# Second expert loop scatters weighted rows in token order, combine loads them densely, and DVE takes each step's normalisation first

## The chip, the cores and the metric

The kernel runs on one core of a Trainium2 chip. The metric is the device time of one execution in microseconds, the median of the runs shown. The engines are PE (TensorE), DVE (VectorE), ACT (ScalarE), POOL (GpSimd) and SP (SyncE, which here only issues DMAs).

## The reference, cut to what matters

Two layers over N = 4096 tokens of D = 256 numbers: a mixer, a first mixture of experts (16 experts, four for each token), an attention, and a second mixture of experts. The change touches the last of these:

```python
p = softmax(x @ Wr + br)                    # 16 experts
w, idx = top_k(p, 2);  w = w / max(sum(w), 1e-9)
for e in range(16):
    h = gelu(layernorm(x @ W1[e] + b1[e], g1[e], be1[e]))
    y += comb[:, e] * (h @ W2[e] + b2[e])   # comb: w at the two experts of a token, else 0
out = layernorm(x + y)
```

Everything is float32 in and out.

## The kernel before, in words

**Layout.** Token p*32 + i lies on partition p, so `x` is [128, NT = 32, 256] in SBUF. `network` (L2736) runs the stages one after the other, each in a block of its own whose end is a barrier of all engines. The last three are `dispatch`, `experts1` and `combine`.

**`dispatch` (L1103 to L1290)** works out, from the logits, which token goes into which slot. Every expert gets whole tiles of 128 slots, `SLOTS1` = 2*32 + 16 = 80 tiles in all. DVE takes the softmax and then, twice, the largest of the 16 probabilities and its place by maximum, comparison, multiplication by a falling ramp, maximum and comparison (L1189 to L1195). The 0/1 mask of the chosen experts goes through two PE products (`pW`, `pN`) that count; a scan turns the counts into positions, the positions into slots (`slot_of`). Then 32 steps turn the table round: DVE makes one-hot rows `oh_lo` (128x256) and `oh_hi` (128x160), ACT scales the latter by the token number (`oh_hw`), and PE adds two products a step into `pI` (L1280), out of which DVE writes `slot_tok` (L1266), the token of each slot. The number of the expert of each tile is packed, six to a word, into `tile_exp`.

**`experts1` (L2547 to L2712)** runs 80 steps, one tile of 128 slots each, in a pipeline that `steps` (L433) writes out: the first and last steps unrolled, the middle as a hardware loop over 8 steps. In step s:
- POOL gathers the rows of tile s from `x3_d` into `e_xg` (L2584, ring of 8), after a copy of four columns of `slot_tok` (L2581) every fourth step, and takes the power -1/2 of the variance of tile s-6 (L2590);
- PE transposes tile s (`pX`, L2619), multiplies tile s-1 by W1 (`pH`, L2628), transposes the normalised tile s-3 (`pHT`, L2637) and multiplies tile s-4 by W2 (`pY`, L2645);
- ACT moves `pX` to `xT` (L2661) and takes the gelu of `pHT` (L2672);
- DVE adds b1 (`hb`, L2693), takes statistics (L2695, L2697) and the variance plus epsilon (L2698) of tile s-1, normalises tile s-2 (`hn`, L2705) and adds b2 to `pY` of tile s-4 (`yo`, L2712);
- SP stores `yo` in slot order to `y_d` (L2600).

`pX`, `pH`, `pHT`, `pY`, `hb`, `hn`, `yo` have two buffers each. The expert of a tile is read by `Experts` (L660): an engine's sequencer loads a word of `tile_exp` into a register (`value_load`, L673), twice in 8 steps on each of PE, ACT and DVE. `Chain` (L33) is a run of instructions of one engine of which each waits for the one before; `hold` (L60) only raises a semaphore.

**`combine` (L1573)** with K = 2 takes one tile of 128 tokens a step: POOL gathers the two rows of each token from `y_d` (L1641, one gather for each of two experts), DVE adds them to x with the weights `slot_w` as scalars (L1739), takes statistics (L1753, L1757) and normalises (L1683), POOL takes the power -1/2 for four tiles at once (L1648), SP stores each tile (128 KB).

**`dispatch0` (L850), `experts0` (L706) and `combine0` (L1305)** are the same three stages of the first mixture, written in another way. `dispatch0` ranks by MAX8 (the eight largest) and MATCH_REPLACE, and stores the weights beside the rows in `x1_d`, whose rows are 272 long. `experts0` gathers rows of 272, and DVE copies the weight of the tile's expert into `wcol` (L833). `combine0` takes its inverse root on DVE by an integer estimate and three Newton steps (L1388 to L1394). `y_d` holds 160 tiles of 128 rows here.

Of the kernel before, what the change touches and what calls it, by code (L numbers as in the profile page):

```python
# [659 lines left out]
class Experts:  # L660
# [7 lines left out]
    def __init__(self, eng, T, n):  # L668
        self.eng, self.words, self.n, self.loaded = eng, T["tile_exp"], n // 8, {}

    def load(self, h, i):
        if not isinstance(h, int) or h <= self.n:
            self.loaded[i] = self.eng.value_load(self.words[0:1, bass.ds(h * 2 + i, 1)], min_val=0,  # L673
                                                 max_val=E_ ** self.IN - 1)
# [428 lines left out]
def dispatch(nc, T, K, n_tiles, sigmoid, tok_id, pre):  # L1103
    with ExitStack() as ctx:
        sb = lambda name, shape, dt=F32: ctx.enter_context(nc.sbuf_tensor(pre + name, shape, dt))
        sem = lambda name: ctx.enter_context(nc.semaphore(pre + name))
        TE = [P, NT, E_]
        score = sb("score", TE)
        work = sb("work", TE)
        cand = sb("cand", TE)  # L1110
        oh = [sb(f"oh{k}", TE) for k in range(K)]
        top = sb("top", [P, NT])
        wsum = sb("wsum", [P, NT])
        mask = sb("mask", TE, F16)
# [12 lines left out]
        pos_hi = sb("pos_hi", [P, NT, K], I32)
        lo = sb("lo", [P, NT, K], F16)
        hi = sb("hi", [P, NT, K], F16)
        before = sb("before", [P, n_tiles, E_])  # L1130
        texp = sb("texp", [P, n_tiles])
        padded = sb("padded", [1, n_tiles + 16])[:, :]
        word = sb("word", [1, n_tiles // 8 + 1, 2])[:, :, :]
        oh_lo = [sb(f"oh_lo{i}", [P, P, K], F16) for i in range(4)]
        oh_hi, oh_hw = ([sb(f"{nm}{i}", [P, n_tiles, K], F16) for i in range(4)] for nm in ("oh_hi", "oh_hw"))
        c32, c16 = T["c32"], T["c16"]
        rev, thr, iota = c32["rev"], c32["thr"], c32["iota"]
        io4, tri, one16 = c16["iota"], c16["tri"], c16["ones"]
        slot_w = T["slot_w"]

        dve_own, sig, mask_done, counted = sem("dve_own"), sem("sig"), sem("mask_done"), sem("counted")
        cent_done, exp_done = sem("cent_done"), sem("exp_done")
        lo_done, hi_done, hw_done = sem("lo_done"), sem("hi_done"), sem("hw_done")
        hot_used, inv_done = sem("hot_used"), sem("inv_done")

        bcE = lambda ap: ap.unsqueeze(2).broadcast_to(TE)
        bcT = lambda ap: ap.unsqueeze(1).broadcast_to(TE)

        with ExitStack() as pctx, nc.Block() as block:
            pW, pN, pI = (pctx.enter_context(nc.psum_tensor(pre + nm, [P, 512], F32)) for nm in ("pW", "pN", "pI"))  # L1150

            @block.scalar
            def _(act):
                act.sem_inc(hw_done, 4)
                if sigmoid:
                    act.activation(score[:, :, :], T["logits"][:, :, :], ACT.Sigmoid).then_inc(exp_done, 1)
                else:
                    act.wait_ge(cent_done, 1)
                    act.activation(work[:, :, :], cand[:, :, :], ACT.Exp).then_inc(exp_done, 1)

                def body(t, h, q, on):
                    act.wait_ge(hi_done, t + 1)
                    act.wait_ge(hot_used, t + 1)
                    hold(act, T)
                    act.activation(oh_hw[q][:, :, :], oh_hi[q][:, :, :], ACT.Identity,
                                   scale=tok_id[:, bass.ds(t, 1)]).then_inc(hw_done, 1)
                steps(act, NT, 0, 4, body)

            @block.vector
            def _(dve):  # L1170
                own = Chain(dve, dve_own)
                tt = lambda out, a, b, op: own.step(dve.tensor_tensor(out, a, b, op))
                if sigmoid:
                    dve.wait_ge(exp_done, 1)
                    tt(work[:, :, :], score[:, :, :], bcT(T["route_b"][:, :]), ALU.add)
                else:

                    lg = T["logits"]
                    tt(lg[:, :, :], lg[:, :, :], bcT(T["route_b"][:, :]), ALU.add)
                    own.step(dve.tensor_reduce(top[:, :], lg[:, :, :], AX.X, ALU.max))  # L1180
                    dve.tensor_tensor(cand[:, :, :], lg[:, :, :], bcE(top[:, :]), ALU.subtract).then_inc(cent_done, 1)
                    dve.wait_ge(exp_done, 1)
                    own.step(dve.tensor_reduce(wsum[:, :], work[:, :, :], AX.X, ALU.add))
                    own.step(dve.reciprocal(wsum[:, :], wsum[:, :]))
                    tt(score[:, :, :], work[:, :, :], bcE(wsum[:, :]), ALU.mult)
                    own.step(dve.tensor_copy(work[:, :, :], score[:, :, :]))

                for k in range(K):
                    own.step(dve.tensor_reduce(top[:, :], work[:, :, :], AX.X, ALU.max))  # L1189
                    tt(cand[:, :, :], work[:, :, :], bcE(top[:, :]), ALU.is_equal)  # L1190
                    tt(cand[:, :, :], cand[:, :, :], bcT(rev), ALU.mult)
                    own.step(dve.tensor_reduce(top[:, :], cand[:, :, :], AX.X, ALU.max))
                    tt(oh[k][:, :, :], bcT(rev), bcE(top[:, :]), ALU.is_equal)
                    if k < K - 1:
                        own.step(dve.scalar_tensor_tensor(out=work[:, :, :], in0=oh[k][:, :, :], scalar=-1e30,  # L1195
                                                          in1=work[:, :, :], op0=ALU.mult, op1=ALU.add))
                for k in range(1, K):
                    src = oh[0] if k <= 1 else cand
                    if k == K - 1:
                        dve.tensor_tensor(mask[:, :, :], src[:, :, :], oh[k][:, :, :], ALU.add).then_inc(mask_done, 1)  # L1200
                    else:
                        tt(cand[:, :, :], src[:, :, :], oh[k][:, :, :], ALU.add)

                dve.wait_ge(mask_done, 1)
                for k in range(K):
                    tt(cand[:, :, :], oh[k][:, :, :], score[:, :, :], ALU.mult)
                    own.step(dve.tensor_reduce(slot_w[:, :, k], cand[:, :, :], AX.X, ALU.add))
                own.step(dve.tensor_reduce(wsum[:, :], slot_w[:, :, 0:K], AX.X, ALU.add))
                if not sigmoid:
                    own.step(dve.tensor_scalar(wsum[:, :], wsum[:, :], 1e-9, None, ALU.max))  # L1210
                own.step(dve.reciprocal(wsum[:, :], wsum[:, :]))
                if sigmoid:
                    own.step(dve.tensor_scalar(wsum[:, :], wsum[:, :], 2.5, None, ALU.mult))
# [55 lines left out]
            def _(pe):  # L1269
# [14 lines left out]
                for q in range(4):  # L1284
                    add(q, q, first=q == 0)
# [1612 lines left out]
```

## Time and profile before

| | |
|---|---|
| median of 3 runs | 1463.5 us (1463.03 to 1464.21) |
| profiled execution | 1464.7 us, span 1462.9 us, mean granted TensorE clock 0.874 |
| busy share of the span | PE 76%, PEld 49%, DVE 64%, ACT 36%, POOL 42% |
| instructions | PE 4579, DVE 2572, ACT 1277, POOL 668 |
| `dispatch` of the second mixture | from about 1091 us of the span |
| `experts1` | from 1141 us |
| `combine` of the second mixture | from 1356 us to the end |

A row of the timeline has the start, the length, the engine, line and operation, the tile written and those read, a count, and in brackets the idle time of the engine before it with what ended it. PEld is PE's weight load. An engine's name with a q (DVEq) is its sequencer: register work, which is not counted as busy.

### The profile page before, as it was taken

The numbers are of one execution on the slowest core, as the hardware profiler recorded it, in microseconds if no ns is written. First come the engines' busy times: TensorE is split into PE (matmuls) and PEld (weight loads), VectorE is DVE, ScalarE is ACT, GpSimd is POOL, SyncE is SP. The second block draws the span as 40 slices with busy tenths as digits, with TensorE's granted clock in tenths as the row PEclk, the third lists the DMA queues.
The fourth block names the chain that finished last, engine by engine and source line by source line (L and its number), as shares of the span: only waits on it lengthen the run. The fifth ranks groups of instructions, "written<-read, shape, count | busy, mean of one in ns | idle before, by whom it ended". The sixth has DMA issues, their size and how long they took to land. (4 is left out here: it accounts for less than half of the span.)

```text
span 1462.9 us, 24289 instructions
## 1 busy us (share of the span) xinstructions
PE 1117.0 (76%) x4579; PEld 723.7 (49%) x4580; DVE 930.5 (64%) x2572; ACT 520.0 (36%) x1277; POOL 610.0 (42%) x668
## 2 busy tenths in 40 slices
PE   7999938967899999967788979774961799999000
PEld 3434317954578778754343434332740577776000
DVE  4667646747644444425798867394769577777465
ACT  3554445423545555531222210002641444444000
POOL 0000021101355555527777254083530566664675
PEclk9999968968699999988898999877985799999555
DMA  5000030146155555555444230401660233333343
GB/s 190 1 0 0 0 117 29 46 133 218 47 159 158 155 154 156 154 148 190 128 137 127 61 70 6 131 0 29 184 225 35 71 106 103 102 104 83 100 129 122
DMA packets 118331, 150.19 MB, mean 103 GB/s; under 512 B 33693, under 2 KB 101629, under 8 KB 117261
## 3 DMA queue, kind: packets, MB, share of 16 engines
q1 hardware_dynamic: 98316, 93.95, 19.9%
q0 software_dynamic: 19968, 55.73, 14.4%
q8 instruction: 17, 0.28, 0.1%
q14 instruction: 30, 0.24, 0.1%
HBM read 101.83 MB, written 47.79 MB: 102 GB/s over the span
## 5 line engine op out<-in xcount | busy, mean ns | idle before, releaser
L735 POOL DMA_INDIRECT e_xg<-x_d,slot_tok x144 | 136.2, 946 | 136.7 <-DVE e_wcol L833 100.0
L772 PE MATMUL e_pH<-R,e_xT 128*128 x576 | 152.0, 387 | 7.7 <-issue 6.8
L1353 POOL DMA_INDIRECT R<-y_d,slot_of x128 | 125.1, 977 | 61.5 <-issue 37.2
L772 PEld LDWEIGHTS e_pH<-R,e_xT 128*128 128x128 f32 x576 | 99.4, 193 | 20.0 <-issue 12.1
L2672 ACT ACTIVATE e_hT<-e_pHT,be,g 128x128 f32<-128x128 f32 x160 | 64.6, 454 | 94.9 <-PE e_pHT L2637 94.8
L838 DVE TENSOR_TENSOR e_hh<-e_sg,e_pH 128x128 f32<-128x128 f32 x144 | 41.5, 288 | 88.4 <-ACT e_sg L802 88.4
L828 DVE COPY e_xT<-e_pX 128x256 f32<-128x256 f32 x144 | 61.1, 424 | 52.5 <-PE e_pX L761 50.8
L2584 POOL DMA_INDIRECT e_xg<-x_d,e_ix x80 | 80.2, 1002 | 28.0 <-POOL e_ix L2581 16.5
L427 POOL TENSOR_TENSOR mx_y_rs<-mx_y_var,half 128x32 f32<-128x32 f32 x1 | 5.4, 5435 | 206.6 <-DVE mx_y_var L418 206.6
L2628 PE MATMUL e_pH<-R,e_xT 128*128 x320 | 85.6, 391 | 6.9 <-ACT e_xT L2661 6.2
L786 PE MATMUL e_pY<-R,e_hT 128*128 x288 | 87.6, 386 | 0.2
L2645 PE MATMUL e_pY<-R,e_hT 128*128 x320 | 85.4, 389 | 0.8 <-ACT e_hT L2672 0.6
L812 ACT ACTIVATE e_yo<-e_pY,e_wcol 128x256 f32<-128x256 f32 x144 | 68.3, 474 | 35.9 <-PE e_pY L786 17.3
L802 ACT ACTIVATE e_sg<-e_pH 128x128 f32<-128x128 f32 x144 | 39.9, 277 | 96.2 <-PE e_pH L772 96.2
L238 PE MATMUL mx_pA<-x,mx_w_in 128*128 x128 | 62.2, 643 | 14.2 <-ACT mx_work L306 8.0
L1641 POOL DMA_INDIRECT c_yg<-y_d,c_ix x64 | 63.2, 988 | 23.3 <-issue 16.2
L1519 PE MATMUL c_pQ<-w_qkv,c_lhs 128*128 128x512 f32 x128 | 71.5, 686 | 0.5 <-ACT c_lhs L1565 0.5
L2590 POOL TENSOR_TENSOR e_rs<-e_var,half 128x1 f32<-128x1 f32 x80 | 50.9, 636 | 45.6 <-DVE e_var L2698 45.0
L2628 PEld LDWEIGHTS e_pH<-R,e_xT 128*128 128x128 f32 x320 | 55.9, 195 | 14.1 <-issue 9.4
L2168 POOL TENSOR_TENSOR R<-w_qkv,x 128x256 f32<-128x256 f32 (+1 forms) x20 | 36.0, 1838 | 62.8 <-DVEq L2346 62.8
L514 PE MATMUL mx_pO<-mx_w_out,mx_xs 128*128 128x256 f32 x256 | 60.5, 393 | 1.3 <-DVE mx_xs L578 1.3
L761 PE MATMUL e_pX<-ident_sb,e_xg 128*128 128x128 f32 x288 | 56.1, 277 | 6.1 <-DMA e_xg<-x_d,slot_tok 6.1
(353 smaller groups left out, 2603.6 us busy)
## 6 DMA issues: line engine op xcount, KB each, us to landing
y_d<-e_yo SPq DMA_DIRECT2D x224, 128.0 KB, 1.7
R<-in_W SPq DMA_DIRECT2D x32, 256.0 KB, 2.7
x<-in_x SPq DMA_DIRECT2D x1, 4096.0 KB, 14.1
x_d<-mx_work SPq DMA_DIRECT2D x8, 512.0 KB, 3.0
x<-x_d SPq DMA_DIRECT2D x8, 512.0 KB, 8.3
R<-in_w13T SPq DMA_DIRECT2D x1, 4096.0 KB, 17.0
R<-in_rope SPq DMA_DIRECT2D x4, 1024.0 KB, 12.3
x_d<-c_xo SPq DMA_DIRECT2D x32, 128.0 KB, 2.4
```

The costliest lines, as they stand in the source:

```text
L238: mm = pe.matmul(ring[n % 2][:, :], w_in[:, k, m * P:(m + 1) * P], xin[:, k, bass.ds(b * L + g * 512, 512)], start=k == 0, stop=k == KD - 1)
L735: pool.indirect_dma_start(xg[t % 8][:, :], None, T["x1_d"], bass.IndirectOffsetOnAxis(ap=T["slot_tok"][:, t:t + 1], axis=0)).then_inc(x_in ...
L772: mm = pe.matmul(pH[r][:, 0:D], xT[r][:, k, :], w, start=k == 0, stop=k == KD - 1)
L786: pe.matmul(pY[r][:, 0:D], hT[r][:, :], w, start=True, stop=True).then_inc(y_full, 1)
L812: act.activation(yo[r][:, :], pY[r][:, 0:D], ACT.Identity, scale=wcol[(q - 3) % 8][:, :]).then_inc(y_done, 1)
L1353: pool.indirect_dma_start(yg[t % RING][:, k * D:(k + 1) * D], None, T["y_d"], bass.IndirectOffsetOnAxis(ap=T["slot_of"][:, t, k:k + 1], ax ...
L1519: mm = pe.matmul(pQ[u % 2][:, :], lhs[u % 2][:, k, :], w[:, k, 0:2 * D], start=False, stop=k == KD - 1)
L1641: pool.indirect_dma_start(yg[q % 4][:, k, :], None, T["y_d"], bass.IndirectOffsetOnAxis(ap=ix[q // 4][:, q % 4, k:k + 1], axis=0)).then_in ...
L2584: pool.indirect_dma_start(xg[q][:, :], None, T["x3_d"], bass.IndirectOffsetOnAxis(ap=ix[q // 4][:, q % 4:q % 4 + 1], axis=0)).then_inc(x_i ...
L2628: mm = pe.matmul(pH[r][:, 0:D], xT[r][:, k, :], row(w1[:, :, k, :], e), start=k == 0, stop=k == KD - 1)
L2645: mm = pe.matmul(pY[r][:, 0:D], hT[r][:, k, :], row(w2[:, :, k, :], e), start=k == 0, stop=k == KD - 1)
L2672: ins = act.activation(hT[r][:, k, :], pHT[r][:, k * P:(k + 1) * P], ACT.Gelu, scale=g1[:, k, bass.ds(e, 1)], bias=be1[:, k, bass.ds(e, 1)])
```

## The change

**`dispatch` becomes `dispatch1`**, written as `dispatch0` is. MAX8 and MATCH_REPLACE take the place of the two argmax passes. The normalised weights `comb` (128 x 32 x 16) are stored into columns 256 to 271 of `x3_d`, whose rows are now 272 long. The 32 one-hot steps are unrolled with rings of 8, and PE adds a third product a step into `pK`, which tells whether a slot's row is its token's first or second. From `pI` and `pK` DVE makes `slot_tok` and `slot_dst`, the row in `y_d` to which the result of each slot goes: row 80*128 + k*4096 + token, or a spare row for an empty slot. POOL splits b2 into three bf16 parts, which SP stores and loads as three rows.

**`experts1`** keeps its 80 steps. POOL, now unrolled, issues in each step one gather (rows of 272) and one indirect scatter of `yo` (of tile s-14) to `y_d`, and nothing else. PE puts b2 into `pY` by a bf16 product of three rows; `pHT` lags by 7 steps and `pY` by 9. ACT takes `xT`, gelu (tile s-8), and now moves `pY` to `yo` (tile s-10) scaled by `wcol`. DVE in a step: `hn` of tile s-6, `wcol` of tile s-4, `hb`, statistics of tile s-1. Its add of b2 and the variance of each step are gone, and the power on POOL; for each four tiles it takes an inverse root in 12 dependent instructions on 128x4, six behind the statistics of the fourth tile and six a step later. PE and DVE load two words for each half of the eight steps, four loads where there were two. `hb` has 8 buffers, `yo` 4.

**`combine` becomes `combine1`.** SP loads `y_d` densely, 16 DMAs of 512 KB (two for each of 8 groups of four tiles), into `y` in the buffer `R`. DVE adds twice for each group (128x1024), takes four statistics and a variance; POOL takes the power of four tiles; DVE makes the shift; ACT normalises tile by tile; SP stores 8 times 512 KB. b2 is no longer loaded to all partitions (2 MB less).

```diff
 class Experts:
-    def __init__(self, eng, T, n):
+    def __init__(self, eng, T, n, ago=0):
...
     def load(self, h, i):
-        if not isinstance(h, int) or h <= self.n:
+        h = h - self.ago
+        if not isinstance(h, int) or 0 <= h <= self.n:
...
-def dispatch(nc, T, K, n_tiles, sigmoid, tok_id, pre):
+def dispatch1(nc, T, W, pre):
...
+                for t in range(NT):
+                    own.mark(dve.max(top8[:, t, :], work[:, t, :]))
+                own.settle()
+                own.step(dve.memset(top8[:, :, K:8], FAR_BELOW))
+                for t in range(NT):
+                    own.mark(dve.match_replace(left[:, t, :], top8[:, t, :], work[:, t, :], -1e30))
+                own.settle()
+                dve.tensor_tensor(mask[:, :, :], left[:, :, 0:E_], work[:, :, 0:E_], ALU.not_equal).then_inc(mask_done, 1)
...
+                for t in range(NT):
+                    pe.wait_ge(lo_done, t + 1)
+                    pe.wait_ge(hw_done, t + 1)
+                    pe.matmul(pI[:, 0:n_tiles], oh_lo[t % RING][:, :, 0], oh_h[t % RING][:, 0, :, 0], start=t == 0, stop=False)
+                    pe.matmul(pI[:, 0:n_tiles], oh_lo[t % RING][:, :, 1], oh_h[t % RING][:, 0, :, 1],
+                              start=False, stop=t == NT - 1)
+                    mm = pe.matmul(pK[:, 0:n_tiles], oh_lo[t % RING][:, :, 1], oh_h[t % RING][:, 1, :, 1],
+                                   start=t == 0, stop=t == NT - 1)
...
 def experts1(nc, T, n, pre):
+    HB, YO, LAG = 8, 4, 14
...
+                for s in range(n + LAG):
+                    if s < n:
+                        if s >= 8:
+                            pool.wait_ge(w_done, s - 7)
+                        pool.indirect_dma_start(xg[s % 8][:, :], None, T["x3_d"],
+                                                bass.IndirectOffsetOnAxis(ap=T["slot_tok"][:, s:s + 1], axis=0)).then_inc(x_in[s % 8], 16)
+                    if s >= LAG:
+                        t = s - LAG
+                        pool.wait_ge(y_done, t + YO + 1)
+                        pool.indirect_dma_start(T["y_d"], bass.IndirectOffsetOnAxis(ap=T["slot_dst"][:, t:t + 1], axis=0),
+                                                yo[t % YO][:, :], None).then_inc(y_stored[t % YO], 16)
...
+                        pe.matmul(pY[r][:, 0:D], ones3[:, :], row(b2, e), start=True, stop=False)
...
+                    if on(10):
+                        t, r = s - 10, (q - 10) % 4
+                        act.wait_ge(y_full, t + 3)
+                        if not isinstance(t, int) or t >= YO:
+                            act.wait_ge(y_stored[r], (h * 2 + (q - 10) // 4) * 16)
+                        act.activation(yo[r][:, :], pY[r % 2][:, 0:D], ACT.Identity,
+                                       scale=wcol[(q - 10) % 8][:, :]).then_inc(y_done, 1)
...
+                new, old = Experts(dve, T, n), Experts(dve, T, n, 1)
+
+                def refine(own, j):
+                    own.step(dve.scalar_tensor_tensor(out=part[j][:, :], in0=rs[j][:, :], scalar=-0.5, in1=rs[j][:, :],
+                                                      op0=ALU.mult, op1=ALU.mult))
+                    own.step(dve.tensor_tensor(part[j][:, :], part[j][:, :], var[j][:, :], ALU.mult))
+                    own.mark(dve.scalar_tensor_tensor(out=rs[j][:, :], in0=part[j][:, :], scalar=1.5, in1=rs[j][:, :],
+                                                      op0=ALU.add, op1=ALU.mult))
...
                 def body(s, h, q, on):
+                    new.before(h, q)
+                    old.before(h, q)
+                    new.after(h, q)
+                    old.after(h, q)
+                    if on(6):
+                        t, r = s - 6, (q - 6) % 8
+                        dve.wait_ge(root_sem, (h * 2 + (q - 6) // 4 + 1) * 12)
                         dve.wait_ge(hT_full, t + 1)
+                        dve.tensor_scalar(hn[r % 2][:, :], hb[r][:, :], mv[:, r, 0:1], rs[r // 4][:, r % 4:r % 4 + 1],
                                           ALU.subtract, ALU.mult).then_inc(hn_done, 1)
                     if on(4):
+                        t, r = s - 4, (q - 4) % 8
+                        e = new.of(q, 4)
+                        if not isinstance(t, int) or t >= 8:
+                            dve.wait_ge(y_done, t + YO - 7)
+                        dve.wait_ge(xT_full, t + 1)
+                        hold(dve, T)
+                        dve.tensor_copy(wcol[r][:, :], xg[r][:, bass.ds(D + e, 1)]).then_inc(w_done, 1)
+                    if on(1):
+                        t, r = s - 1, (q - 1) % 8
...
+                        if r % 4 == 3:
+                            root_begun(Chain(dve, root_sem, h * 2 + (q - 4) // 4, 12), r // 4)
+                    if on(2) and q % 4 == 1:
+                        root_ended(Chain(dve, root_sem, h * 2 + (q - 5) // 4, 12), (q - 2) % 8 // 4)
...
+def combine1(nc, T, out_rows, pre):
...
+                for g in range(G4):
+                    t = slice(GT * g, GT * (g + 1))
+                    dve.wait_ge(y_in[g], 16 * K)
+                    own.step(dve.tensor_tensor(y[:, 0, t, :], y[:, 0, t, :], y[:, 1, t, :], ALU.add))
+                    own.step(dve.tensor_tensor(x[:, t, :], x[:, t, :], y[:, 0, t, :], ALU.add))
+                    if g > 0:
+                        shifts(g - 1)
+                    for i in range(GT):
+                        own.mark(dve.bn_stats(st[i % 2][:, :], x[:, GT * g + i, :]))
+                        own.settle()
+                        own.step(dve.bn_aggr(mv[:, GT * g + i, :], st[i % 2][:, :]))
+                    dve.tensor_scalar(var[:, t], mv[:, t, 1], EPS, None, ALU.add).then_inc(var_done, 1)
```

## Rows read from the trace of the kernel before

**Rows 1.** Chain of waits from 1140 us to the end, shares by line.

```profile
by line: POOL c_yg L1641 13.9%; issue 12.5%; POOL c_rs L1648 2.3%; DMA c_yg<-y_d,c_ix 0.9%; POOL c_ix L1636 0.6%; DMA out_x<-c_xo 0.5%; DVE c_sm L1739 0.3%; DVE c_xo L1683 0.3%; POOLq L63 0.2%; POOLq L441 0.1%; POOLq L1636 0.1%; POOLq L1638
```

**Rows 2.** Busy time of each engine by stretch: dispatch, expert loop, combine.

```profile
core 0: us, PE busy (x) PEld busy (x) DVE busy (x) ACT busy (x) POOL busy (x), PEclk, DMA share, GB/s
1091.00:1141.00 50.00, 10.92 (x66) 4.40 (x66) 43.38 (x122) 12.55 (x33) 0.00 (x0) 0.50 0.19 78
...
1200.00:1240.00 40.00, 37.39 (x192) 28.98 (x191) 30.04 (x96) 18.87 (x48) 26.66 (x36) 1.00 0.33 102
...
1356.00:1463.00 107.00, 0.00 (x0) 0.00 (x0) 62.37 (x168) 0.00 (x0) 73.45 (x80) 0.50 0.39 118
```

**Rows 3.** Timeline of DVE, one step of the loop and the period's ends.

```profile
1266.98 0.42 DVE L2693 TENSOR_TENSOR e_hb<-e_pH,b 128x256 f32<-128x256 f32 x1 [1.21 <-PE e_pH L2628]
1267.44 0.43 DVE L2695 BATCH_NORM_STATS2 e_st<-e_hb 128x6 f32<-128x256 f32 x1
1268.02 0.18 DVE L2697 BATCH_NORM_AGGREGATE e_mv<-e_st 128x2 f32<-128x6 f32 x1 [0.15 <-DVE e_st L2695]
...
1268.32 0.41 DVE L2705 TENSOR_SCALAR e_hn<-e_hb,e_mv,e_rs 128x256 f32<-128x256 f32 x1
1268.65 0.42 DVE L2712 TENSOR_TENSOR e_yo<-e_pY,b 128x256 f32<-128x256 f32 x1
1269.23 0.42 DVE L2693 TENSOR_TENSOR e_hb<-e_pH,b 128x256 f32<-128x256 f32 x1 [0.16 <-issue]
...
1271.44 0.41 DVE L2705 TENSOR_SCALAR e_hn<-e_hb,e_mv,e_rs 128x256 f32<-128x256 f32 x1 [0.80 <-POOL e_rs L2590]
...
1287.04 0.42 DVE L2693 TENSOR_TENSOR e_hb<-e_pH,b 128x256 f32<-128x256 f32 x1 [1.15 <-PE e_pH L2628]
```

**Rows 4.** Register loads of a word, by engine, durations min/median/max in ns.

```profile
L673 DVEq TENSOR_LOAD <-tile_exp x22: 300/306/318, 1141.6 to 1348.8; - x22
```

**Rows 5.** Timeline of DVE, first and last of twelve root instructions in combine0.

```profile
671.80 0.15 DVE L1388 TENSOR_SCALAR c_var<-c_mv 128x1 f32<-128x1 f32 x1
...
673.91 0.16 DVE L1394 SCALAR_TENSOR_TENSOR c_rs<-c_half_rs,c_rs 128x1 f32<-128x1 f32 x1
```

**Rows 6.** One line's instructions: the weight column in experts0, durations in ns.

```profile
L833 DVE COPY e_wcol<-e_xg x144: 143/154/156, 391.2 to 642.7; 128x1 f32 x144
```

**Rows 7.** Timeline: two gathers of combine, one behind the other.

```profile
1358.50 0.95 POOL L1641 DMA_INDIRECT c_yg<-y_d,c_ix  x1 [0.30 <-issue]
1359.76 0.94 POOL L1641 DMA_INDIRECT c_yg<-y_d,c_ix  x1 [0.30 <-issue]
```

**Rows 8.** Groups of instructions from 1200 to 1320 us: gathers of experts1.

```profile
L2584 POOL DMA_INDIRECT e_xg<-x_d,e_ix x48 | 48.2, 1004 | 16.4 <-POOL e_ix L2581 9.9 <-issue 6.5
```

**Rows 9.** DMA issues: KB each, us from issue to landing.

```profile
x<-x_d SPq DMA_DIRECT2D x8, 512.0 KB, 8.3
...
e_xg<-x_d,e_ix POOLq DMA_INDIRECT x80, 2.8
```

**Rows 10.** Timeline: dispatch's ends, ranking in dispatch0, fill and drain of experts1.

```profile
322.28 2.68 DVE L969 MAX8 d_top<-d_work 128x8 f32<-128x20 f32 x32
...
1091.66 0.69 DVE L1172 TENSOR_TENSOR logits<-logits,route_b 128x512 f32<-128x512 f32 x1 [6.36 <-PEq L2847]
...
1125.86 0.29 DVE L1259 TENSOR_TENSOR d_oh_lo<-c_sb,d_lo 128x256 f16<-128x256 f16 x1 [0.34 <-DVE d_hi L1254]
...
1142.22 1.06 POOL L2584 DMA_INDIRECT e_xg<-x_d,e_ix  x1 [0.85 <-POOL e_ix L2581]
...
1145.13 0.66 PE L2619 MATMUL e_pX<-ident_sb,e_xg 128*128 128x128 f32 x2 [5.01 <-DMA e_xg<-x_d,e_ix]
...
1346.71 0.42 DVE L2693 TENSOR_TENSOR e_hb<-e_pH,b 128x256 f32<-128x256 f32 x1 [0.61 <-PE e_pH L2628]
...
1356.12 0.19 POOL L1636 COPY c_ix<-slot_of 128x8 int32<-128x8 int32 x1 [7.24 <-PEq L1618]
```

**Rows 11.** Busy time by stretch where PE pauses: columns as in the second group.

```profile
670.00:740.00 70.00, 55.57 (x158) 26.50 (x156) 56.95 (x162) 13.03 (x29) 53.54 (x54) 0.90 0.40 116
```

More of the change, by code:

```diff
@@ L1170, in _ @@
             def _(dve):
-                own = Chain(dve, dve_own)
+                own = Chain(dve, own_sem)
                 tt = lambda out, a, b, op: own.step(dve.tensor_tensor(out, a, b, op))
[L1173 to L1196, printed above, removed]
@@ L1215, in _ @@
[L1215 to L1216 removed]
+                tt(lg[:, :, :], T["logits"][:, :, :], bcT(T["route_b"][:, :]), ALU.add)
+                own.step(dve.tensor_reduce(top[:, :], lg[:, :, :], AX.X, ALU.max))
+                dve.tensor_tensor(cent[:, :, :], lg[:, :, :], bcE(top[:, :]), ALU.subtract).then_inc(cent_done, 1)
+                own.mark(dve.memset(work[:, :, E_:PAD], FAR_BELOW))
+                own.mark(dve.memset(ones[:, :], 1.0))
@@ new lines, in _ @@
+                own.step(dve.scalar_tensor_tensor(out=place[:, :, :], in0=place[:, :, :], scalar=1.0, in1=mask[:, :, :],
+                                                  op0=ALU.add, op1=ALU.mult))
+                for t in range(NT):
+                    own.mark(dve.max(pos8[:, t, :], place[:, t, :]))
+                own.settle()
+                own.step(dve.tensor_scalar(slot_no[:, :, :], pos8[:, :, 0:K], -1.0, None, ALU.add))
+                own.mark(dve.tensor_scalar(pos_lo[:, :, :], slot_no[:, :, :], P - 1, None, ALU.bitwise_and))
@@ L1264, in _ @@
-                steps(dve, NT, 0, 4, body)
-                dve.wait_ge(inv_done, 1)
-                own.step(dve.tensor_scalar(T["slot_tok"][:, 0:n_tiles], pI[:, 0:n_tiles], float(MID_ID), None, ALU.add))
+                dve.wait_ge(inv_done, 1)
+                own.step(dve.tensor_scalar(above[:, :], pI[:, 0:n_tiles], 0.0, None, ALU.is_gt))
+                own.step(dve.scalar_tensor_tensor(out=tok[:, :], in0=above[:, :], scalar=-1.0, in1=pI[:, 0:n_tiles],
+                                                  op0=ALU.mult, op1=ALU.add))
@@ new lines, in _ @@
+                own.settle()
+                own.step(dve.scalar_tensor_tensor(out=T["slot_dst"][:, :], in0=spare[:, :], scalar=float(DST0), in1=dst[:, :],
+                                                  op0=ALU.add, op1=ALU.add))
+            @block.gpsimd
+            def _(pool):
+                part = [b2_parts[:, i, :] for i in range(3)]
+                own = Chain(pool, S("pool_own"))
+                pool.wait_ge(b2_in, 16)
+                own.step(pool.tensor_copy(part[0], b2[:, :]))
+                own.step(pool.tensor_tensor(b2_left[:, :], b2[:, :], part[0], ALU.subtract))
+                own.step(pool.tensor_copy(part[1], b2_left[:, :]))
+                own.step(pool.tensor_tensor(b2_left[:, :], b2_left[:, :], part[1], ALU.subtract))
+                pool.tensor_copy(part[2], b2_left[:, :]).then_inc(parts_done, 1)
@@ L1277, in add @@
+                for t in range(NT):
                     pe.wait_ge(lo_done, t + 1)
-                    pe.wait_ge(hw_done, t + 5)
-                    for k in range(K):
-                        mm = pe.matmul(pI[:, 0:n_tiles], oh_lo[q][:, :, k], oh_hw[q][:, :, k],
-                                       start=first and k == 0, stop=last and k == K - 1)
-                    mm.then_inc(inv_done if last else hot_used, 1)
-                for q in range(4):
-                    add(q, q, first=q == 0)
```

687 lines of the change are left out of this document (209 added, 478 removed).

## The prediction

> **What bounds the kernel now.** I read the chain of waits first, over the last 320 us only, since all that the change touches stands there. The gathers of combine are its largest entry, 13.9% of the stretch, with their issue gaps behind them [rows 1]: combine is a stage bound by POOL. The busy time by stretch then shows three stages with three limits [rows 2]. In dispatch (50 us) DVE is busy 43.4 us and PE sits at the half clock of 1.2 GHz. In the expert loop PE is busy 37.4 of 40 us, 2.34 us a step of 16 in the stretch, at the full clock, DVE 30.0, POOL 26.7. In combine (107 us) PE does nothing, POOL is busy 73.5 us and DVE 62.4. So the change takes work from a POOL-bound stage and puts it into a PE-bound one; the question is which engine then bounds the loop. For that I read the timeline of DVE by start times, not by busy time [rows 3]: eight steps take 1287.04 - 1266.98 = 20.06 us, 2.51 a step.
>
> **Dispatch.** From its first DVE instruction to the first gather it takes 1142.22 - 1091.66 = 50.6 us, 34.2 of them ahead of the first one-hot at 1125.86 [rows 10]. The new form drops a dozen of the 0.69 us instructions over 128x512 [rows 10] (two argmax passes, four for the weights, four for the places, with the first of each kept in part) and adds two MAX8 passes of 2.68 us and a MATCH_REPLACE pass of 32 pairs, between one and two times a MAX8 pass; I take 4.9, near the upper end. Written out that is 27.6 us ahead of the first one-hot, 6.6 less. The one-hot phase of 32 steps in some 14 us (0.45 a step) gets three PE products a step in place of two at the half clock: +1.7 (0 if DVE's two instructions still set the pace, +3.7 if PE waits on ACT). Five small instructions for `slot_dst` at 0.2 lie ahead of the barrier, +1.0; the ring of index copies before the first gather goes, -0.5. Sum -4.4, between -7 and -2. The store of weights in pieces of 64 B and the b2 round trip lie beside the one-hots: nothing, or +5 if they end last.
>
> **The expert loop.** POOL first: gathers one behind the other start 1.26 us apart [rows 7], so gather and scatter take 2.5 us a step if a scatter costs what a gather does. No row shows a scatter: it could cost less than 1.26, which changes nothing while POOL is not last, or more, and is hidden up to 1.9. PE has 2.51 a step now, and adds a bf16 product (0.1, less than a quarter of a float32 one over as many columns) and two register loads in eight steps (0.3 each, [rows 4]): 2.65 at the full clock. ACT takes the evacuation: about 2 a step.
>
> DVE, by start-to-start times [rows 3]: `hb` to statistics 0.46, statistics to aggregate 0.58, both kept. Aggregate to `hn` is 0.30 now with the variance between; with the variance gone but two waits against register values in its place I take 0.41. `hn` to the next operation is 0.33 now; the weight column reads its place from a register behind two waits, so 0.45. The column itself is 154 ns [rows 6]; to the next `hb` I take 0.33, a little over half of the 0.58 that the b2 add has today, since it is a third as long but the address is again made in a register. Sum 2.23 us a step, 17.8 in eight; with the bare instructions alone it would be 2.0 and 16. To this come, in eight steps:
> - two roots of twelve dependent instructions: twelve of them take 673.91 + 0.16 - 671.80 = 2.3 us in combine0 [rows 5]; with the wait at their end 4.7 to 5.0;
> - four register loads and the loop: the load is 0.31 us [rows 4] with register work around it; the one before the `hn` of 1271.44 kept DVE idle 0.80 [rows 3]. 0.65 each, with 0.5 to 0.7 for the loop's branch: 3.3; 2.0 if half of it runs under an instruction.
>
> Period 17.8 + 4.8 + 3.2 = 25.8 us, 3.22 a step, range 23 to 27. That is above PE (21.2) and POOL (20.1), so DVE becomes the bound, and a root has nothing to hide behind.
>
> Length: from the first transposes (1145.13) to the `hb` of tile 79 (1346.71) it takes 201.6 us now [rows 10]. After: 22.9 to the `hb` of tile 7 (3.9 to the first, seven steps, half a pair of roots, loads), then nine periods of 25.8 = 232, so 255. +53.4, between +28 and +64.
>
> **Drain.** From the `hb` of tile 79 to combine's first instruction it takes 1356.12 - 1346.71 = 9.4 us [rows 10]. The pipeline is now ten steps deep: root 2.5, normalisations of the last four tiles and their way through PE and ACT some 11, a scatter 1.3 with 2.8 to land if it lands as a gather does [rows 9], barrier 0.6: 18. +8.6, between +6 and +11.
>
> **Combine.** It takes 106.8 us now (1356.12 to the span's end of 1462.9). After: the first pair of 512 KB loads lands after half of the 8.3 us that the median of eight such needs [rows 9], with the issue 5.7. Each group on DVE: two additions of 128x1024, 1.22 each (0.42 for 256 columns [rows 3], 0.69 for 512 [rows 10], 0.27 more for each 256), four statistics with aggregate of 0.78 [rows 3], variance and shift with no wait: 5.6; eight make 45. Behind the last group: power 1.05, shift, four normalisations of 0.41 on ACT, a store of 512 KB, the end: 9. Sum 59.7, -47, between -53 and -40. The loads (8.4 MB) are hidden behind DVE: at half of eight such transfers, 2.1 MB, in 8.3 us [rows 9] they take 33 us of the 45.
>
> **Sum.** -4.4 + 53.4 + 8.6 - 47.1 = +10.5 us. The profiled execution's 1464.7 becomes 1475; it lies 1.2 above the median of the runs, so the median becomes 1474.
>
> **Rivals.**
> - **DVE's terms overlap and the loop is faster** (faster than before). Its sequencer runs ahead: the register work of a load and of the next wait passes under the 0.4 us instruction before it, and the roots run while PE fills both `pH`. For it: the gap before most instructions in [rows 3] is 0.15 or nothing. Against: the 0.80 and 1.21 of idle in the same rows. With a period of 23.0 the loop is 25 us shorter than in my sum: 1449. It decides for faster from a period of 24.6 down, where 9 x 1.2 takes up the 10.5. It can't go under 21.2, PE's period.
> - **The clock falls** (slower). DVE's two pauses in eight steps leave PE nothing for 2 us and more, and PE is busy 74% of the time instead of 93%. Where PE was busy 55.6 of 70 us the granted clock was 0.90 and no longer 1.00 [rows 11]. At 1.2 GHz a PE step of 2.34 is 4.6 us, above DVE's 3.2. If a quarter to a third of the loop runs so, it costs 0.3 a step, 22 us: 1496. The Trainium skill, TensorE: Matmul & The Clock Gate, section "HAM oscillation — how this bites in real kernels", says that repeated pauses of PE between bursts of products make it lose its clock; rows 11 agree in direction with 0.90.
> - **A scatter costs more than 1.9 us of POOL** (slower). Then POOL is last; at 2.2, 3.5 us a step, +21: 1495. The Trainium skill, GPSIMD Engine Reference, section "Key points", says that POOL shares its SBUF interfaces with DVE and that instructions of DVE with two SBUF inputs contend with it. The gathers take 1004 ns beside the busy DVE [rows 8] against 0.94 to 0.95 in combine [rows 7], so the trace agrees, with 0.06 us; at twice that a step POOL would still be hidden.
> - **Combine is bound by its DMAs**: with the stores beside the loads 12.6 MB at the same rate are 50 us and more in place of 45, and the stage saves 35 only: 1486.
>
> **How the numbers follow.** The forecast case, DVE-bound with a period of 24 to 27 and the full clock, gets 0.46 and its own range 1460 to 1488. The overlap rival 0.23, the clock 0.17, the scatter 0.07, the DMA-bound combine 0.07. A measurement of this kernel can tell 0.2%, 3 us. Faster: 0.23 and 0.04 from the low end of the forecast, 0.27. Same: 0.08, out of the forecast case. Slower: 0.34 of it and the three slow rivals, 0.65. The range for eight in ten is 1448 to 1500.
>
> **What would show it.** DVE without idle time but for its waits on itself, `hb` of a tile and that of the eighth after it 25.8 us apart, PE's pauses ended by `hb` or `hn`: the DVE bound. The root's twelve at 0.19 each, the loads at 0.65. Granted clock 1.00 in the loop, against 0.8 to 0.9 for the clock rival. POOL's idle time before the gather ended by `wcol`, not by issue; otherwise the scatter rival. In combine DVE back to back with groups 5.6 apart. The prediction is wrong if the period lies outside 23 to 27, if the scatter costs over 1.9 us, or if combine takes less than 53 or more than 67 us.

## The result, and the profile after

The changed kernel takes 1458.3 us (median of 6, 1457.1 to 1463.2) against 1463.6 of the kernel before beside it: a ratio of 0.9969, 95% interval 0.9954 to 0.9984. A second series of it gave 1458.2 us and 0.9950 (0.9934 to 0.9967). It is faster by 5 us, 0.3%; 1474 was forecast, slower.

The first fence is the page of the changed kernel: busy shares, the chain that ended last by engine and by line, the scatters' group and two kinds of DMA with the time to landing.

```profile
PE 1153.2 (79%) x4693; PEld 742.0 (51%) x4694; DVE 928.3 (64%) x2778; ACT 564.4 (39%) x1389; POOL 565.1 (39%) x581
DVE 2%; DMA 0%; issue 0%; POOL 0%; ACT 0%; POOLq 0%; ACTq 0%; SPq 0%
DVE c_st L2459 1%; DVE x L2455 1%; DVE R L2454 1%; DVE c_mv L2461 0%; DMA R<-y_d 0%; POOL c_rs L2469 0%; ACT x L2477 0%; DVE c_var L2462 0%; DVE c_shift L2448 0%; POOLq L2430 0%; ACTq L2430 0%; SPq L2435 0%
L2263 POOL DMA_INDIRECT y_d<-e_yo,slot_dst x80 | 79.1, 989 | 39.0 <-issue 21.0
y_d<-e_yo,slot_dst POOLq DMA_INDIRECT x80, 2.4
R<-y_d SPq DMA_DIRECT2D x16, 512.0 KB, 8.8
```

The chain at the end is DVE's now, where POOL's gathers stood [rows 1]. A scatter takes POOL 989 ns, what a gather does [rows 7, 8].

By stretch, as in [rows 2]: dispatch, the loop, the loop's end, combine.

```profile
core 0: us, PE busy (x) PEld busy (x) DVE busy (x) ACT busy (x) POOL busy (x), PEclk, DMA share, GB/s
1091.00:1134.00 43.00, 12.74 (x100) 6.63 (x100) 39.65 (x239) 11.97 (x33) 1.12 (x5) 0.50 0.21 60
...
1200.00:1240.00 40.00, 34.40 (x167) 24.52 (x165) 26.15 (x102) 20.01 (x52) 24.61 (x26) 1.00 0.29 88
...
1376.00:1394.00 18.00, 15.27 (x48) 9.13 (x47) 5.79 (x25) 7.04 (x18) 5.83 (x7) 0.72 0.13 44
1394.00:1461.00 67.00, 2.33 (x9) 1.30 (x9) 40.45 (x96) 18.60 (x37) 17.37 (x12) 0.55 0.50 196
```

No engine is full in the loop. PE fell from 37.4 busy of 40 to 34.4, and DVE from 30.0 to 26.2, though DVE is what the loop waits for, as the experiments show: part of its lost time is register work, which no busy share counts.

The stages are cut by the same instructions as in [rows 10]. These are the rows of the changed kernel that cut them: DVE's first instruction of dispatch, the first one-hot, the first gather, the first transposes, the last `hb`, the last scatter, combine's first load and first addition.

```profile
1092.30 0.69 DVE L1174 TENSOR_TENSOR d_lg<-logits,route_b 128x512 f32<-128x512 f32 x1 [5.79 <-PEq L2619]
...
1119.46 0.24 DVE L1232 TENSOR_TENSOR d_oh_h<-c_sb,d_hi 128x160 f16<-128x160 f16 x1
...
1134.63 1.06 POOL L2258 DMA_INDIRECT e_xg<-x_d,slot_tok  x1 [34.55 <-SPq L2248]
...
1137.68 0.66 PE L2282 MATMUL e_pX<-ident_sb,e_xg 128*128 128x128 f32 x2 [6.03 <-DMA e_xg<-x_d,slot_tok]
...
1376.95 0.42 DVE L2404 TENSOR_TENSOR e_hb<-e_pH,b 128x256 f32<-128x256 f32 x1
...
1398.05 0.97 POOL L2263 DMA_INDIRECT y_d<-e_yo,slot_dst  x1 [0.30 <-issue]
1406.02 9.12 SPq L2435 DMA_DIRECT2D R<-y_d  x16
1411.84 1.23 DVE L2454 TENSOR_TENSOR R<-R 128x1024 f32<-128x1024 f32 x1 [25.10 <-DMA R<-y_d]
```

| us | before | predicted | after |
|---|---|---|---|
| ahead of dispatch | 1091.7 | 1091.7 | 1092.3 |
| dispatch to first gather | 50.6 | 46.2 | 42.3 |
| first gather to first transposes | 2.9 | 2.9 | 3.0 |
| loop, to the last `hb` | 201.6 | 255.0 | 239.3 |
| from there to combine | 9.4 | 18.0 | 29.1 |
| combine | 106.8 | 59.7 | 55.3 |

Combine gives back 51.5 us and dispatch 8.2, the loop costs 37.7 and its end 19.7. The sum, with 0.7 ahead and at the gathers, is -1.6 for these two executions. The part ahead of dispatch has the same instructions, but for the row pitch of one store and the load of b2 that went. It ended between 1085.3 and 1096.7 us in the profiled executions of this study. So stages are compared by their own lengths, and whole kernels by medians.

### The profile page after: what moved, and what is told of

Read it like the earlier page. It is cut to its first block and busy times, and to the rows that moved or that the text cites. A ratio compares the mean times of both kernels' runs of the same rounds, so it can differ in the third digit from the quotient of the medians.

```text
span 1461.3 us, 24114 instructions
## 1 busy us (share of the span) xinstructions
PE 1153.2 (79%) x4693; PEld 742.0 (51%) x4694; DVE 928.3 (64%) x2778; ACT 564.4 (39%) x1389; POOL 565.1 (39%) x581
## 5 line engine op out<-in xcount | busy, mean ns | idle before, releaser
L736 POOL DMA_INDIRECT e_xg<-x_d,slot_tok x144 | 136.2, 946 | 136.7 <-DVE e_wcol L834 100.0
L2258 POOL DMA_INDIRECT e_xg<-x_d,slot_tok x80 | 77.3, 966 | 103.5 <-DVE e_wcol L2398 55.6
L773 PEld LDWEIGHTS e_pH<-R,e_xT 128*128 128x128 f32 x576 | 99.3, 193 | 20.4 <-issue 12.6
L2292 PE MATMUL e_pH<-R,e_xT 128*128 x320 | 88.4, 401 | 13.5 <-DVE e_hb L2404 7.7
L2263 POOL DMA_INDIRECT y_d<-e_yo,slot_dst x80 | 79.1, 989 | 39.0 <-issue 21.0
L2311 PE MATMUL e_pY<-R,e_hT 128*128 x320 | 94.1, 418 | 0.0
L787 PE MATMUL e_pY<-R,e_hT 128*128 x288 | 87.7, 387 | 0.4 <-issue 0.2
L2328 ACT ACTIVATE e_xT<-e_pX 128x256 f32<-128x256 f32 x80 | 30.7, 384 | 113.0 <-PE e_pX L2282 113.0
L2311 PEld LDWEIGHTS e_pY<-R,e_hT 128*128 128x128 f32 x320 | 56.3, 196 | 14.8 <-issue 1.1
L1795 PE MATMUL at_bank<-R,ident_sb 128*128 128x256 f32 x128 | 55.8, 609 | 8.9 <-DVE R L1856 6.4
## 6 DMA issues: line engine op xcount, KB each, us to landing
R<-in_rope SPq DMA_DIRECT2D x4, 1024.0 KB, 11.1
```

Of the source, the lines that this page charges most:

```text
L736: pool.indirect_dma_start(xg[t % 8][:, :], None, T["x1_d"], bass.IndirectOffsetOnAxis(ap=T["slot_tok"][:, t:t + 1], axis=0)).then_inc(x_in ...
L773: mm = pe.matmul(pH[r][:, 0:D], xT[r][:, k, :], w, start=k == 0, stop=k == KD - 1)
L787: pe.matmul(pY[r][:, 0:D], hT[r][:, :], w, start=True, stop=True).then_inc(y_full, 1)
L2258: pool.indirect_dma_start(xg[s % 8][:, :], None, T["x3_d"], bass.IndirectOffsetOnAxis(ap=T["slot_tok"][:, s:s + 1], axis=0)).then_inc(x_in ...
L2263: pool.indirect_dma_start(T["y_d"], bass.IndirectOffsetOnAxis(ap=T["slot_dst"][:, t:t + 1], axis=0), yo[t % YO][:, :], None).then_inc(y_st ...
L2292: mm = pe.matmul(pH[r][:, 0:D], xT[r][:, k, :], row(w1[:, :, k, :], e), start=k == 0, stop=k == KD - 1)
```

## The experiments

All start from the changed kernel. Theory A: DVE, with its roots and register loads, sets the loop's period of 24.3 us in eight steps. Theory B: PE does, at 2.57 us a step back to back.

**The changed kernel again.** 

> The changed kernel once more, for its own spread. Its profiled execution took 1463.2 us, five others 1457.1 to 1460.5. If the difference is the length of the stretch behind the last hb add, where PE ran at the half clock, the loop's period stays 24.3 us and the time from the last hb to combine's first load (29.1 us) varies by some 5 us.

It gave 1458.2 us (1452.4 to 1459.7). The period was 24.3 again. From the last `hb` to combine's first load it took 26.2 us instead of 29.1. These are PE's pause and the windows behind it, first of the changed kernel, then of the repeat:

```profile
1381.20 0.44 PE L2302 MATMUL e_pHT<-ident_sb,e_hn 128*128 128x128 f32 x2 [2.69 <-DVE e_hn L2389]
...
1384.00:1387.00 3.00, 3.00 (x8) 1.94 (x8) 0.41 (x1) 1.33 (x5) 0.97 (x1) 0.50 0.12 44
1387.00:1390.00 3.00, 3.00 (x9) 1.93 (x8) 0.00 (x0) 1.42 (x4) 0.97 (x1) 0.50 0.12 44
```

```profile
1377.37 0.44 PE L2302 MATMUL e_pHT<-ident_sb,e_hn 128*128 128x128 f32 x2 [2.69 <-DVE e_hn L2389]
...
1380.00:1383.00 3.00, 3.00 (x10) 2.07 (x10) 0.83 (x2) 1.47 (x5) 0.97 (x1) 0.67 0.08 29
1383.00:1386.00 3.00, 2.73 (x15) 1.74 (x14) 0.00 (x0) 2.03 (x6) 1.52 (x2) 1.00 0.17 59
```

Behind the last `hb` PE waits for DVE's root and normalisation, 2.69 us in both. Behind that pause the granted clock fell to 0.50, 1.2 GHz. In the changed kernel it stayed there for 9 us, in the repeat it was back at 1.00 after some 3. In the traces of this study the clock fell behind each of the five pauses of 2.5 to 2.7 us at this place. Of the four executions with one of 1.3 to 1.4 us it fell in one, that of the root on POOL. Why it stays down for 3 us or for 9 is not shown. The two traces differ by 7.0 us, of which 2.9 lie here and 3.6 ahead of dispatch.

**Without the unused register loads.**

```diff
-                new, old = Experts(dve, T, n), Experts(dve, T, n, 1)
+                new = Experts(dve, T, n)
...
-                    old.before(h, q)
...
-                    old.after(h, q)
```

> The changed kernel without the two register loads in eight steps by which DVE fetches a word that it never uses. Theory A, DVE sets the loop's period of 24.3 us: two loads at 0.7 us go, 1.4 us a period, 13 us over the loop: 1445. Theory B, PE sets it (2.57 us a step back to back, with pauses of its own for four loads): less than 3 us, 1455 to 1458.

1441.2 us, ratio 0.9841 (0.9828 to 0.9854): 17 us less. The period fell from 24.3 to 22.9, as expected of A, and the loop from 239.0 (in the repeat) to 225.1 us. Its end fell from 26.2 to 24.1 us, without the half clock. B falls as the only limit. The loads look like this on DVE's timeline, where hardly any of it counts as busy (the changed kernel):

```profile
1227.69 0.42 DVE L2404 TENSOR_TENSOR e_hb<-e_pH,b 128x256 f32<-128x256 f32 x1 [0.17 <-issue]
1228.15 0.43 DVE L2406 BATCH_NORM_STATS2 e_st<-e_hb 128x6 f32<-128x256 f32 x1
1228.73 0.18 DVE L2408 BATCH_NORM_AGGREGATE e_mv<-e_st 128x2 f32<-128x6 f32 x1
1231.02 0.41 DVE L2389 TENSOR_SCALAR e_hn<-e_hb,e_mv,e_rs 128x256 f32<-128x256 f32 x1 [2.11 <-PE e_pHT L2302]
1231.61 0.15 DVE L2398 COPY e_wcol<-e_xg 128x1 f32 x1 [0.17 <-issue]
1231.99 0.42 DVE L2404 TENSOR_TENSOR e_hb<-e_pH,b 128x256 f32<-128x256 f32 x1 [0.22 <-issue]
```

The idle 2.11 us are put down to PE's `pHT`, but those transposes began at 1230.18 and took 0.38. What ran up to 1230.9 was DVE's own sequencer: the loop's branch and two loads.

**The root on POOL.**

```diff
+                    if s % 4 == 0 and 8 <= s < n + 8:
+                        j = s // 4 - 2
+                        pool.wait_ge(root_begun_, j + 1)
+                        pool.tensor_tensor(rs[j % 2][:, :], var[j % 2][:, :], T["half"][:, 0:4], ALU.pow).then_inc(root_sem, 1)
...
-                            root_begun(Chain(dve, root_sem, h * 2 + (q - 4) // 4, 12), r // 4)
...
+                            j = r // 4
+                            dve.tensor_scalar(var[j][:, :], mv[:, 4 * j:4 * j + 4, 1], EPS, None, ALU.add).then_inc(root_begun_, 1)
```

> The changed kernel with the inverse root as one power of four tiles on POOL, as combine does it, and one instruction on DVE in place of twelve. Theory A: 11 instructions of 0.20 us, 4.4 us a period if PE allowed it; PE's 2.57 us a step and its pauses of 1.4 allow about 2.3, so the period falls to 22 and the time by 22 us: 1436. Theory B: within 4 us of the changed kernel. If POOL gets in the way (power 1.05 us beside gather and scatter, 2.8 us a step), the loop is slower than the changed one.

1435.6 us, 0.9796 (0.9780 to 0.9812): A again, as forecast. But the period of 22.7 us is not PE's, which the next two show.

**Both cuts.** 

> Both cuts of work on DVE at once: no unused register loads, and the root as a power on POOL. Each alone gave 17 and 22 us. Theory A, DVE alone sets the period: they add up, less what PE's 2.57 us a step allows, a period of 21.3 us: 1424. Theory C, with the root on POOL the period of 22.7 is POOL's (eight gathers and eight scatters at 1.28 and two powers at 1.24 with its issue, 23.0 us): nothing is gained on top of the root alone, 1434 to 1437, and POOL has no idle time.

1431.9 us, 0.9778 (0.9760 to 0.9796), between the two forecasts; the period stayed at 22.7, the loop at 217.7 us (219.3 with the root alone). Theory C holds: its period is the one that stayed, and POOL's timeline has no gap but the issue:

```profile
1228.91 0.98 POOL L2264 DMA_INDIRECT y_d<-e_yo,slot_dst  x1 [0.30 <-issue]
1230.20 0.97 POOL L2259 DMA_INDIRECT e_xg<-x_d,slot_tok  x1 [0.30 <-issue]
1231.48 0.98 POOL L2264 DMA_INDIRECT y_d<-e_yo,slot_dst  x1 [0.30 <-issue]
1232.48 1.05 POOL L2269 TENSOR_TENSOR e_rs<-e_var,half 128x4 f32<-128x4 f32 x1
1233.72 1.01 POOL L2259 DMA_INDIRECT e_xg<-x_d,slot_tok  x1 [0.19 <-issue]
```

**No register load on DVE.** Cut: `e = new.of(q, ...)` becomes `e = 0` in both places, and no word is loaded. DVE then takes the b1 row and the weight column of expert 0 for every tile: the kernel leaves out the choice of the expert there.

> The changed kernel with no register load on DVE at all: its b1 row and its weight column are those of expert 0 (this part of the computation is changed), roots as in the changed kernel. If DVE's time adds up, two more loads at 0.7 us go and the period falls from the 22.9 us of the kernel without the unused word to 21.5: 1428. If PE is by then the bound, it stays at 22.3 and above: 1436.

1419.2 us, 0.9690 (0.9673 to 0.9707), a period of 20.8: 9 us better than expected of the 1.4 us of two more loads. Now PE is full:

```profile
1240.00:1280.00 40.00, 40.00 (x204) 30.54 (x201) 29.89 (x124) 23.47 (x62) 30.78 (x31) 1.00 0.35 105
```

Four register loads, and the address work that hangs on them, cost 24.3 - 20.8 = 3.5 us a period at least, 32 us over nine. PE's floor is 20.8 us. Its own four loads are hidden there, since its row has no idle time.

**The scatter replaced by a dense store.**

```diff
-                        pool.indirect_dma_start(T["y_d"], bass.IndirectOffsetOnAxis(ap=T["slot_dst"][:, t:t + 1], axis=0),
-                                                yo[t % YO][:, :], None).then_inc(y_stored[t % YO], 16)
...
+                    sp.dma_start(T["y_d"][SLOTS1 * P * 0 + t * P:t * P + P, :], yo[t % YO][:, :]).then_inc(y_stored[t % YO], 16)
```

The wait for the last stores moves to SP as well. The kernel leaves out the reordering: combine reads rows that this execution did not write.

> The changed kernel with each yo stored by SP in slot order in place of POOL's scatter; the combine then reads rows that were not written in this execution (the reordering is left out). It takes 1.28 us a step from POOL. If the scatter is hidden in the loop, the period stays 24.3 us. If it contends with DVE or holds the gathers back, the period falls. Behind the loop POOL can drain early: combine's first load 5 to 7 us earlier, 1451.

1449.7 us, 0.9896 (0.9880 to 0.9913). The period is 24.2: the scatter is hidden in the loop and does not hold DVE up. The end is 5.1 us shorter (21.1 instead of 26.2), and the whole trace 5.3 shorter than the repeat's. The medians differ by 8.5; where the other 3 lie, no trace shows. The end's difference is POOL's `DRAIN`, which ends a block and which here began at 1359.2, far ahead of the others. One line's instructions, for the blocks of the changed kernel's loop, of its combine, and, of the kernel before, of the loop and of combine:

```profile
L2248 POOLq DRAIN  x1: 5042/5042/5042, 1400.7 to 1400.7; - x1
L2430 POOLq DRAIN  x1: 1107/1107/1107, 1454.9 to 1454.9; - x1
```

```profile
L2570 POOLq DRAIN  x1: 7334/7334/7334, 1348.2 to 1348.2; - x1
...
L1618 POOLq DRAIN  x1: 6388/6388/6388, 1456.3 to 1456.3; - x1
```

Behind indirect DMAs it takes 5.0 us and more; in combine, which has none now, it ends with the power. Before, that of the loop ended at 1355.5, with SP still at work until 1355.8, and was hidden. That of combine ended at 1462.7, 1.0 us behind SP, and was the last thing that the kernel did. After the change the last work of the loop is POOL's, and all of its drain is exposed.

**Combine's loads ahead of the barrier.** SP waits for the last scatters in the loop's block and issues the dense loads there; POOL no longer waits.

```diff
+            @block.sync
+            def _(sp):
                 for i in range(YO):
-                    pool.wait_ge(y_stored[i], 16 * (n // YO))
+                    sp.wait_ge(y_stored[i], 16 * (n // YO))
+                sp.wait_ge(y_done, n + YO)
...
+                for g in range(NT // GT):
+                    for k in range(2):
+                        sp.dma_start(T["y_tok"][:, k, GT * g:GT * (g + 1), :], rows(k, g)).then_inc(T["y_in"][g], 16)
```

> The changed kernel with combine's dense loads issued by SP inside the expert loop's block, as soon as the last scatter has landed, ahead of the barrier at which POOL drains for 5.0 us. If that drain is what keeps combine from starting, the loads start 5.5 us earlier and the time falls by 5 us: 1453. If it is other work, nothing changes.

1457.3 us, 0.9947 (0.9934 to 0.9959): no gain. The first load started at 1399.4, 2.6 us behind the last scatter instead of 8, but the first addition only at 1409.1. The last of SP's sixteen issues (446 ns each at the median) began at 1406.9, and SP's own drain at 1408.7, so now SP came last to the barrier; POOL's drain had ended at 1402.8. A new wait had taken the old one's place.

**Four loads ahead of it, without the unused word.** `range(NT // GT)` becomes `range(2)`, the other twelve stay in combine.

> The kernel without the unused register loads (1441), with four of combine's sixteen dense loads issued ahead of the barrier and twelve behind it. With all sixteen ahead SP needed 0.47 us for each issue, 7.5 us, and came last to the barrier, which ate the gain. Four take 1.9 us and stay under POOL's drain of 5.0 us, so DVE's first add starts 5.5 us earlier: 1436. If the drain is not what the others wait for, 1441.

1435.7 us, 0.9802 (0.9785 to 0.9818), 5.4 less than without the early loads, as expected: from the last `hb` to the first addition 23.7 us in place of 29.0. So the drain was what kept combine from starting. Two things got round it: the loads no longer wait for it, and, since POOL no longer waits for the scatters to land, it ended 6.0 us behind the start of the last scatter in place of 7.7. How the 5.4 us divide between the two, no run shows.

**With all roots on POOL, and with half of them.** The second has the power for groups of an even number and the twelve instructions for the others.

> No unused register loads, the root of all groups as a power on POOL, and four of combine's loads ahead of the barrier. The loop stays at POOL's period of 22.7 us, the early loads give the same 5.4 us as they did before: 1432 - 5.4 = 1426.5. If the early loads do not add to the others, 1430 and more.

> As that kernel, but only every second group of four tiles has its root as a power on POOL; the other half keeps the twelve instructions on DVE. In eight steps POOL then has 20.5 + 1.2 = 21.8 us, DVE 22.9 - 2.3 = 20.6, PE 20.7. If the loop's period is the busiest engine's sum, it falls from 22.7 to 21.8, 8 us over the loop: 1418.5. If the pauses of the three engines add instead of covering each other, it stays at 22.5 and above: 1426.

1425.2 us, 0.9765 (0.9733 to 0.9796), and 1426.5 us, 0.9759 (0.9741 to 0.9777). The early loads add as forecast. With shared roots the period fell to 22.0, as forecast, but the kernel gained nothing that these runs can tell. The loop was only 2.5 us shorter (214.8 against 217.3): with POOL as the bound the first period takes 20.1 us, since the pipeline is not yet full, and 22.6 with shared roots; and the end grew by 1.2. Either is 35 to 37 us faster than the kernel before.

**Combine with one addition left out.**

```diff
-                    own.step(dve.tensor_tensor(y[:, 0, t, :], y[:, 0, t, :], y[:, 1, t, :], ALU.add))
```

> The changed kernel with the first of combine's two additions left out, so that a token gets the result of one expert only; all sixteen loads stay. If DVE sets combine's pace, each group of 5.4 us loses 1.25 us, 8.8 us in all for the seven groups that do not wait for a load: 1449. If the loads or the stores set it, the time stays at 1458.

A token gets the result of one expert only. 1453.6 us, 0.9940 (0.9921 to 0.9958): 5 less, half of what was expected. Groups start 5.06 us apart instead of 5.38; 1.25 went and 0.9 came back. The shift of a group now waits for POOL's power of the group before:

```profile
1408.94 1.22 DVE L2454 TENSOR_TENSOR x<-x,R 128x1024 f32<-128x1024 f32 x1
1411.17 0.16 DVE L2448 SCALAR_TENSOR_TENSOR c_shift<-c_mv,c_rs 128x4 f32<-128x4 f32 x1 [1.01 <-POOL c_rs L2468]
...
1439.48 1.91 POOL L2468 TENSOR_TENSOR c_rs<-c_var,half 128x4 f32<-128x4 f32 x1 [3.14 <-DVE c_var L2461]
...
1444.54 1.01 POOL L2468 TENSOR_TENSOR c_rs<-c_var,half 128x4 f32<-128x4 f32 x1 [3.14 <-DVE c_var L2461]
```

In the changed kernel the second addition covers that wait, so DVE is its bound; the loads are not, or nothing would have been gained.

## Why the prediction was wrong, step by step

The sum was +10.5 us and should have been -1.6. Term by term: dispatch 3.9 too dear, the loop 15.7, combine 4.4; the loop's end 11.1 too cheap (8.2 by the repeat), and 0.7 elsewhere. The three signs by which the prediction would have called itself wrong all stayed away: the period of 24.3 lies within 23 to 27, a scatter costs less than 1.9 us, combine lies within 53 to 67. But 23 to 27 is 36 us of time over nine periods, too wide to hold the sign of a change of 5.

- **DVE's quick step, the term that decided.** The prediction put 2.23 us on it: 0.41 from aggregate to `hn`, 0.45 from `hn` to the column, 0.33 to `hb`. The trace has 0.22, 0.33 and 0.31, and `hb` to `hb` 1.8 to 1.9 where neither root nor load falls between: 3 us less in eight steps, 26 in nine periods. The register work for the column's waits passes under the 0.41 us of `hn` ahead of it (`hn` runs from 1241.30 to 1241.71; DVE's sequencer has its semaphore work at 1241.3 and the column's address at 1241.5). The prediction named this as its first rival and gave it 0.23; "with the bare instructions alone it would be 2.0" was nearer, and still too long. The starts of `hb` over one period, from 1231.99 above to 1256.30:

```profile
1236.72 0.42 DVE L2404 TENSOR_TENSOR e_hb<-e_pH,b 128x256 f32<-128x256 f32 x1 [0.22 <-issue]
...
1240.05 0.42 DVE L2404 TENSOR_TENSOR e_hb<-e_pH,b 128x256 f32<-128x256 f32 x1 [0.22 <-issue]
...
1241.86 0.42 DVE L2404 TENSOR_TENSOR e_hb<-e_pH,b 128x256 f32<-128x256 f32 x1
...
1243.76 0.42 DVE L2404 TENSOR_TENSOR e_hb<-e_pH,b 128x256 f32<-128x256 f32 x1
...
1246.91 0.42 DVE L2404 TENSOR_TENSOR e_hb<-e_pH,b 128x256 f32<-128x256 f32 x1 [0.28 <-issue]
...
1250.14 0.42 DVE L2404 TENSOR_TENSOR e_hb<-e_pH,b 128x256 f32<-128x256 f32 x1 [0.16 <-issue]
...
1252.04 0.42 DVE L2404 TENSOR_TENSOR e_hb<-e_pH,b 128x256 f32<-128x256 f32 x1 [0.17 <-issue]
...
1256.30 0.42 DVE L2404 TENSOR_TENSOR e_hb<-e_pH,b 128x256 f32<-128x256 f32 x1 [0.22 <-issue]
```

- **Roots and loads** were somewhat too small. Steps with half a root take 3.15 to 3.33 us, 1.3 to 1.5 more than a quick one: 5.4 us a period for 4.8. The step behind the loop's branch takes 4.30, the next with loads 1.6 more than its root explains: 4.0 for 3.2. So 15.0 + 5.4 + 4.0 make, to rounding, the 24.3 us; 17.8 + 4.8 + 3.2 were forecast. The mechanism was the one forecast, that DVE becomes the bound and that roots and loads have nothing to hide behind, and the experiments bear it out (17 and 22 us for the two).
- **The rival that won** decided for faster from a period of 24.6 down, and 24.3 is below it. It won by half: waits are hidden, as it said, but roots and loads are not, and its period of 23.0 (1449 us) was not reached either. By its own reckoning 24.3 is worth 3 us (nine periods of 0.3); the 11 that the loop's end cost on top were paid by dispatch, combine and a fill 1.8 us shorter than forecast. That these cancel, so that the time comes out near those 3 us, is luck.
- **The loop's end** missed two things. It put the barrier at 0.6 us, having read it from a block in which POOL's 7.3 us of draining had cover: from the start of the last scatter to the first load it took 8.0 us for 4.7. And it took PE's steps there at the full clock: from the last `hb` to the last scatter it took 21.1 us for 13.5. In the repeat, with the half clock for some 3 us, that was still 18.2, so the steps themselves were also put too short; no run separates that.
- **One-hots of dispatch**: 27.2 us to the first of them, 27.6 forecast. But the items that the prediction names do not make its 6.6 us: a dozen instructions of 0.69 are 8.7 with their issue, the new passes 10.3. More than a dozen went, and with them two of 1.49 us for the expert of each tile, which it does not name; that the total fits is partly luck. The phase itself was to grow by 1.7 us for the third product; it shrank, from some 14 us to 12.6. DVE's pair of one-hots, 0.35 us a step, set the pace (before, DVE lost 0.18 us to PE in every fourth step; rings of eight in place of four would explain that it does not now, but no run has them alone), and PE kept it at the half clock with three products. The lower bound of that term, zero, was not low enough.
- **Combine** held: DVE-bound, 5.38 us a group for 5.6, first addition 5.8 us behind the first load for 5.7. The load-bound rival falls by the leaving out of an addition.
- **Clock rival**: not in the loop, where the granted clock is 1.00 with PE at 86% busy; but in the loop's end, at 0.50. The Trainium skill, TensorE: Matmul & The Clock Gate, section "HAM oscillation — how this bites in real kernels", has PE's pauses between bursts as the cause; here pauses of 2.5 to 2.7 us at the loop's end were each followed by it, and those of 1.4 in each period were not.
- **Scatter rival**: it did not come. A scatter and its issue take 1.28 us, below the 1.9 from which it would have counted.
- **PE's added product** costs 0.21 us a step (`pY` at 1230.50 and 1230.70), where 0.1 was forecast. PE's floor came out at 20.8 us for 21.2 all the same.

## What to carry to other kernels

Price a step of a full engine by start-to-start times, and register work as two cases, hidden under an instruction of 0.4 us or exposed behind a short one; here that choice was the sign of the result. When work moves from a bound stage into another, sum every engine with its issue gaps and register loads: in eight steps DVE stood at 24.3 us, PE at 20.8 and POOL at 20.5, so each cut only uncovered the next. And when an engine becomes the last in its block, its drain and its barrier turn from nothing into a term.

## What the hardware showed that was not expected

- POOL's `DRAIN` at the end of a block with indirect DMAs takes 5.0 to 7.8 us: 5.0 where it begins after the last scatter has landed. In combine, without such DMAs, it takes 1.1.
- POOL's power of 128x4 takes 1.91 us where DVE adds two SBUF tiles of 128x1024 beside it, and 1.01 where DVE stands still. With one such addition beside it, in the kernel with one left out, it takes the same 1.91 as with two. The Trainium skill, GPSIMD Engine Reference, section "Key points", names DVE instructions with two SBUF inputs as contending for the interfaces that both share; the trace agrees, with 0.9 us on one small instruction.
- A register load on DVE costs 0.7 us of its sequence (two of them 1.4 us a period). The other two, with the address work that hangs on them, cost at least 2.1 (22.9 - 20.8). None of it appears in a busy share.
